# Two-layer graph network on one core: ranking the edges by column sums in chunks of 32 columns, with 16-bit integers

## The chip, the core and the metric
The kernel runs on one core of one Trainium2 chip, in one launch. The metric is device time in microseconds (us): 4761.63 us before the change, the median of three runs (4753.2 to 4763.42). Lower is better.

The engines named below are TensorE (PE, with its weight loads listed as PEld), VectorE (DVE), ScalarE (ACT), GpSimd (POOL) and SyncE (SP). SBUF holds 128 partitions. PSUM is where TensorE writes.

## The reference, cut to what matters
```
edge_index = stack([src, dst])                        # 106250 edges, 6250 nodes
h = relu(layernorm(x));  x = x + GAT(h)               # layer 0, sums over the edges of one src
h = relu(layernorm(x));  x = x + RGCN(h)              # layer 1, sums over the edges of one dst
# GAT:  alpha = softmax over the edges of one src of leaky_relu(s[src] + t[dst])
#       out[n] = sum over edges with src == n of alpha * Wh[dst]
# RGCN: out[n] = sum over edges with dst == n of (h @ W_r[type])[src] / degree(type, dst)
```
Both layers need the edges grouped by node. The kernel groups them by tile of 128 nodes (49 tiles), once by src and once by dst, and then works on groups of 512 slots that belong to one tile.

## The kernel before, in words
**The stages.** One program, in time order: constants and the packing of each edge into a number; a counting pass; the placing tables; the sort loop, with layer norm and the projection of layer 0 woven in; reading the sorted records back; layer 0 over 268 groups; relation products; layer 1 over 268 groups; output. The change touches everything up to the end of the sort loop.

**The data of the sort.** Edges lie as 128 partitions x 832 columns. There are two sorts (by src, by dst), each of 13 batches of 64 columns, so 26 batches (`ALLB`). A batch is `CPB` chunks of `CCOL` columns (4 of 16 before), and `SPB` sub-batches (8 of 8 columns). Within a chunk the edges of one tile get consecutive places in *granules* of 16 slots. A chunk can fill up to `JL` x 128 granules (`JL` = 2 before), and each block of 128 granules is written to DRAM by one indirect DMA of POOL with an addition.

**Counting pass.** For each batch DVE compares the tile numbers with all 49 tile ids (`hot_tiles`, a 49 x 64 one-hot in 16-bit floats) and PE counts it with 8 products against `onerow` (line 678), adding up in PSUM. Then DVE computes layer-norm statistics, and from the counts the bases (lines 498 to 535) and, after a DMA that spreads a table to all partitions, the granules' destinations for both sorts (lines 537 to 543).

**Sort loop, batch i.** DVE builds the one-hot again (`hot_b`), and pair and quad sums of it (`pair_up`, `quad_up`). PE computes each edge's rank: per sub-batch six products (`rank_edges`, lines 695 to 701), read out by ACT (`move_ranks`, line 379), eight times in a batch. DVE multiplies ranks and one-hot (`mask`), adds over the 49 tiles in five halvings and `place`, turns the place into granule and offset (`whole`, `split`, `join`, `narrow`), and for the batch before (k = i - 1) builds the one-hot of granule columns (`hot_columns`), multiplies it with the two halves of the edge value (`put_value`, twice), and builds the one-hot of granule rows (`hot_rows`, four). PE multiplies these column by column (`compaction` of batch i - 2, 64 products), ACT moves the result to a stage buffer (`move_packed`, three buffers) and POOL issues the indirect DMAs (line 344), each after the DMA of two chunks before has landed.

**What sets the order.** Each engine has one written-out list; the waits are on counting semaphores. On PE, batch i is: ranks of i, with layer norm's transposes and the projection of two node tiles between them, then the compaction of i - 2. On DVE the steps of i, i + 1 and i - 1 alternate so that no step waits for the one just ahead of it. ACT keeps PE's order.

Of the kernel before, what the change touches and what calls it, by code (L numbers as in the profile page):

```python
# [19 lines left out]
I32 = mybir.dt.int32  # L20
ALU = mybir.AluOpType
# [12 lines left out]
CCOL = 16  # L34
SUBC = 8
COLS = -(-(ECOL + 1) // BCOL) * BCOL
BATCHES = COLS // BCOL
CPB = BCOL // CCOL
SPB = BCOL // SUBC
CHUNKS = COLS // CCOL  # L40
SUBS = COLS // SUBC
PAIRS = BCOL // 2
GRAN = 16
JL = 2
HI = JL * GRAN
assert SUBS <= P and P * CCOL + TILES * 2 * (GRAN - 1) <= GRAN * JL * P
# [12 lines left out]
MIDDLE = 2048  # L59
# [46 lines left out]
def build(nc, A, out):  # L106
    ctx = ExitStack()
    with ctx:
# [65 lines left out]
        past = [shared([CHUNKS, TILES + 1])]  # L174
        carve.at = max(carve.at, shared.at)
        edge_tile = carve([SORTS, COLS], F16)
        edge_val = carve([SORTS, 2, COLS], F16)
        HOTS = 3
        hot = [carve([TILES, BCOL], F16) for _ in range(HOTS)]
        rank = [carve([TILES, BCOL], F16) for _ in range(2)]  # L180
        pairs = carve([TILES, PAIRS], F16)
        quads = carve([TILES, PAIRS // 4], F16)
        hi_hot = carve([HI, BCOL], F16)
        hi_val = [carve([2, HI, BCOL], F16)]
        zero = Carve(carve.at)([2 * GROUP])
        hi_val.append(carve([2, HI, BCOL], F16))
        lo_hot = [carve([P, CCOL], F16) for _ in range(CPB)]
# [15 lines left out]
        rowid = sbe("rowid", [P, P, CCOL], F16)  # L203
# [6 lines left out]
        same = sbe("same", [P, P], F16)  # L210
        before = sbe("before", [P, P], F16)
# [13 lines left out]
        base = sbe("base", [P, SORTS, TILES], F16)  # L225
        base_f = sbe("base_f", full2)
# [7 lines left out]
        dest_f = sbe("dest_f", [P, CHUNKS, JL])  # L234
        dest = [sbe(f"dest{s}", [P, CHUNKS, JL], I32) for s in range(SORTS)]
        spot = [sbe(f"spot{i}", [P, BCOL], F16) for i in range(2)]
        spot_i = sbe("spot_i", [P, BCOL], I32)
        field_i = sbe("field_i", [P, 3, BCOL], I32)
        field = [sbe(f"field{i}", [P, 2, BCOL], F16) for i in range(2)]
# [4 lines left out]
        with ExitStack() as ps:  # L244
            pT = psum(ps, "pT", [P, 2, P])
            pP = psum(ps, "pP", [P, 512])
            pN = [psum(ps, f"pN{i}", [P, 512]) for i in range(SORTS)]
            pR = [psum(ps, f"pR{i}", [P, 512]) for i in range(2)]
            pC = [psum(ps, f"pC{i}", [P, 512]) for i in range(2)]
# [11 lines left out]
            (hots, paired, quaded, rank_ps, rank_out, masked, halved, placed, fielded, joined, fields, hi_hots, values, lo_hots,  # L261
             compact, staged) = (sem(x) for x in (
                 "hots", "paired", "quaded", "rank_ps", "rank_out", "masked", "halved", "placed", "fielded", "joined", "fields", "hi_hots",
# [8 lines left out]
            with nc.Block() as block:  # L272
# [48 lines left out]
                def _(g):  # L321
# [28 lines left out]
                def _(act):  # L350
# [22 lines left out]
                    def move_ranks(i, q):  # L373
                        n = i * SPB + q
                        act.wait_ge(rank_ps, n + 1)
                        if q == 0 and i >= 2:
                            act.wait_ge(placed, i - 1)
                        c, j = q // 2, q % 2
                        act.activation(rank[i % 2][:, :, c * CCOL + j:(c + 1) * CCOL:2],
                                       pR[n % 2][:, 0:TILES * SUBC].rearrange("p (b k) -> p b k", k=SUBC), ACT.Copy).then_inc(rank_out, 1)  # L380

                    def move_packed(i):
                        act.wait_ge(compact, CPB * (i + 1))
                        if i >= STAGES:
                            for m in range(2):
                                act.wait_ge(scattered[m], 16 * JL * CPB // 2 * (i - STAGES + 1))
                        for j in range(JL):
                            last = act.activation(stage[i % STAGES][:, :, j, :].rearrange("p c (f w) -> p c f w", f=2),  # L388
                                                  pC[i % 2][:, 0:CPB * 2 * HI].rearrange("p (c f j w) -> p j c f w", c=CPB, f=2, j=JL)[:, j], ACT.Copy)
                        last.then_inc(staged, 1)  # L390
                    for i in range(ALLB + 2):
                        tiles = [t for t in range(LN * i, LN * i + LN)]
                        for q in range(SPB):
                            if i < ALLB:
                                move_ranks(i, q)
                            if q % 2 == 1 and q // 2 < LN:
                                t = tiles[q // 2]
                                for lag, fn in ((0, norm), (1, move_hT), (2, move_proj)):
                                    if 0 <= t - lag < TILES:
                                        fn(t - lag)  # L400
                        if i >= 2:
                            move_packed(i - 2)
# [13 lines left out]
                def _(v):  # L416
# [32 lines left out]
                    v.tensor_copy(rowid[:, :, :], iota_i[:, :, None].to_broadcast([P, P, CCOL]))  # L449
                    v.tensor_copy(tileid[:, :, :], iota_i[:, 0:TILES, None].to_broadcast([P, TILES, BCOL]))  # L450
                    v.tensor_single_scalar(chunk_of[:, :], iota_i[:, :], 1, ALU.arith_shift_right)
                    chain(v.tensor_single_scalar(chunk_me[:, :], gid_i[:, 0:1], 1, ALU.arith_shift_right))
                    v.tensor_tensor(same[:, :], chunk_of[:, :], chunk_me[:, 0:1].to_broadcast([P, P]), ALU.is_equal)
# [7 lines left out]
                    v.tensor_copy(edge_tile, ints)  # L461
# [25 lines left out]
                    def hot_tiles(i, slot):  # L487
                        s, cols = batch_columns(i)
                        return v.tensor_tensor(hot[slot], tileid[:, :, :], edge_tile[:, s, None, cols].to_broadcast([P, TILES, BCOL]), ALU.is_equal)

                    for i in range(ALLB):
                        if i >= HOTS:
                            v.wait_ge(hots_counted, i - HOTS + 1)
                        hot_tiles(i, i % HOTS).then_inc(hots_a, 1)
# [3 lines left out]
                    for s in range(SORTS):  # L498
                        v.wait_ge(hots_counted, (s + 1) * BATCHES)
                        with nc.allow_low_precision(reason="whole numbers up to 1024"):  # L500
                            v.tensor_reduce(count16[:, s, :], pN[s][:, 0:TILES * SUBC].rearrange("p (b k) -> p b k", k=SUBC), AX.X, ALU.add).then_inc(counts, 1)

# [18 lines left out]
                    v.scalar_tensor_tensor(base_f[:, :, :], step[:, :, 0, 0:TILES], float(GRAN), upto, ALU.mult, ALU.add)  # L521
# [3 lines left out]
                    v.tensor_tensor(base_f[:, :, :], base_f[:, :, :], chunk_at, ALU.subtract)  # L525
                    chain(v.tensor_scalar(step[:, :, 1, TILES:TILES + 1], gap[:, :, TILES - 1:TILES], -1.0, float(GRANS), ALU.mult, ALU.add))
                    v.tensor_copy(eps[:, :], eps[:, :]).then_inc(steps_ready, 1)
                    v.scalar_tensor_tensor(base[:, :, :], base_f[:, :, :], float(-MIDDLE), off_i[:, :, :], ALU.add, ALU.add).then_inc(steps_ready, 1)
# [8 lines left out]
                    for s in range(SORTS):  # L537
                        v.wait_ge(steps_in, 16 * (s + 1))
                        for j in range(JL):
                            chain(v.scalar_tensor_tensor(past[0], steps[:, :, 0, :], gid[:, j:j + 1], steps[:, :, 1, :], ALU.is_le, ALU.mult))  # L540
                            chain(v.tensor_reduce(dest_f[:, :, j], past[0], AX.X, ALU.add))
                        chain(v.tensor_tensor(dest[s][:, :, :], dest_f[:, :, :], gid[:, None, :].to_broadcast([P, CHUNKS, JL]), ALU.add))
                        v.tensor_copy(eps[:, :], eps[:, :]).then_inc(dests, 1)

                    def hot_b(i):
                        if i >= HOTS:
                            v.wait_ge(rank_ps, (i - HOTS + 1) * SPB)
                        hot_tiles(i, i % HOTS).then_inc(hots, 1)

                    def pair_up(i):  # L550
                        v.wait_ge(hots, i + 1)
                        if i >= 1:
                            v.wait_ge(rank_ps, i * SPB)
                        four = hot[i % HOTS].rearrange("p b (k z i) -> p b k z i", z=2, i=2)
                        v.tensor_tensor(pairs.rearrange("p b (k i) -> p b k i", i=2), four[:, :, :, 0, :], four[:, :, :, 1, :], ALU.add).then_inc(paired, 1)

                    def quad_up(i):
                        v.wait_ge(paired, i + 1)
                        four = pairs.rearrange("p b (c z i) -> p b c z i", z=4, i=2)
# [861 lines left out]
```

## Time and profile before
| | us |
|---|---|
| median of three runs | 4761.63 |
| the profiled execution's own time | 4759.16 |
| its span, first to last instruction | 4757.5 |
| counting pass starts on DVE | 27.9 |
| first one-hot of the sort loop | 154.85 |
| first read-back of the sorted records is issued | 853.05 |

Over the span PE is busy 83%, DVE and POOL 58% each, ACT 29%; the mean granted TensorE clock is 0.824. These are means over stages with different limits, so the change has to be read in the stretch that it touches. In the rows below, "idle before <-X" is the time for which the engine sat idle ahead of a group and who released it; "issue" is time in which it waited for nothing that the profile shows. "PEclk" of a stretch is the granted TensorE clock as a share of 2.4 GHz: 1.00 is 2.4 and 0.50 is 1.2 GHz.

### The profile page before, as it was taken

Reading aid. Unit: us, or ns where it says so; the run is one execution under the profiler, and the core shown is the slowest. Engines: PE = TensorE matmul, PEld = TensorE weight load, DVE = VectorE, ACT = ScalarE, POOL = GpSimd, SP = SyncE. Lnnn points to the kernel's source line nnn. Section 1 sums busy time; section 2 is a strip of 40 time slices with the busy share of each in tenths; the row PEclk is TensorE's granted clock in tenths of the full one; section 3 lists DMA queues with packets and bytes.
Section 4 is the critical chain, followed back from the end, with each engine's and each line's share of the span. In section 5 each row is a group of like instructions: output and inputs, shape, how many; then the busy total and the mean of one; then the engine's idle time right before and its main releaser. Section 6 shows DMA issues by size and latency. Waiting matters only on the chain. (4 is left out here: it accounts for less than half of the span.)

```text
span 4757.5 us, 86560 instructions
## 1 busy us (share of the span) xinstructions
PE 3932.9 (83%) x23728; PEld 3131.7 (66%) x23729; DVE 2776.3 (58%) x7470; ACT 1368.1 (29%) x4239; POOL 2769.7 (58%) x2633
## 2 busy tenths in 40 slices
PE   3488887399999999999729999998877877777776
PEld 1366666399999999999714444445666666666654
DVE  8565665587787787787574444444444444444442
ACT  0222322165565565565402111111111111111110
POOL 0066667377777777777302222223777777777773
PEclk8677766599899899998859999998787777777776
DMA  4112112244444444436732332233433333333368
GB/s 129 30 15 17 17 16 14 79 101 102 101 102 102 100 101 101 101 100 89 83 91 124 130 134 123 123 139 113 101 99 101 97 100 99 100 99 100 99 88 114
DMA packets 188775, 436.94 MB, mean 92 GB/s; under 512 B 81340, under 2 KB 111252, under 8 KB 182420
## 3 DMA queue, kind: packets, MB, share of 16 engines
q0 software_dynamic: 132864, 286.77, 29.8%
q1 hardware_dynamic: 55828, 149.09, 8.3%
q8 instruction: 48, 0.79, 0.1%
q14 instruction: 35, 0.29, 0.0%
HBM read 311.98 MB, written 123.72 MB: 92 GB/s over the span
## 5 line engine op out<-in xcount | busy, mean ns | idle before, releaser
L878 POOL DMA_INDIRECT arena<-wh_table,idx_ring x1072 | 1084.8, 1012 | 403.9 <-issue 314.5
L1297 POOL DMA_INDIRECT arena<-rel_table,idx_ring x1072 | 1085.2, 1012 | 335.8 <-issue 314.0
L1345 PE MATMUL rA<-arena 128*128 128x256 f32 x2144 | 764.3, 519 | 326.5 <-issue 195.4
L1345 PEld LDWEIGHTS rA<-arena 128*128 128x128 f32 x2144 | 532.2, 260 | 436.8 <-issue 282.9
L1252 PE MATMUL qH<-arena,hT 128*128 128x512 f32 x1568 | 688.0, 596 | 0.0
L344 POOL DMA_INDIRECT records<-arena,dest x208 | 421.5, 2027 | 421.9 <-ACT arena L388 353.8
L896 ACT ACTIVATE arena<-arena,expo 128x128 f32<-128x128 bf16 x2144 | 652.4, 390 | 6.2 <-DVE expo L1023 6.2
L956 PE MATMUL pA<-arena 128*128 128x129 f32 x4288 | 608.2, 301 | 0.9 <-ACT arena L896 0.9
L1116 POOL TENSOR_TENSOR inv_deg<-inv_deg,arena 128x16 f32 x268 | 176.0, 657 | 726.6 <-ACT arena L1219 577.8
L1392 DVE TENSOR_TENSOR X<-X,rA 128x256 f32 x268 | 112.8, 421 | 784.0 <-PE rA L1345 782.6
L956 PEld LDWEIGHTS pA<-arena 128*128 128x128 f32 x4288 | 562.6, 212 | 1.1 <-ACT arena L896 1.1
L1252 PEld LDWEIGHTS qH<-arena,hT 128*128 128x128 f32 x1568 | 292.8, 189 | 371.3 <-issue 371.3
L1313 ACT ACTIVATE arena<-rX 128x512 f32<-128x512 bf16 x268 | 160.1, 597 | 1246.6 <-PE rX L1324 1235.9
L1000 DVE TENSOR_REDUCE tile_max<-pX 128x1 f32<-128x512 f32 x536 | 344.8, 685 | 128.1 <-PE pX L945 127.7
L1179 DVE COPY arena<-qH 128x512 f32<-128x512 f32 x196 | 135.2, 690 | 395.8 <-PE qH L1252 395.7
L993 DVE SCALAR_TENSOR_TENSOR arena<-arena,e_rec 128x512 f32<-128x512 bf16 x536 | 346.8, 689 | 0.3 <-issue 0.3
L929 PE MATMUL pS<-SM,arena 128*128 x2144 | 297.8, 261 | 53.1 <-DVE z L980 45.0
L910 ACT ACTIVATE arena<-pM 128x512 f32<-128x512 bf16 x268 | 160.3, 598 | 621.6 <-PE pM L920 621.6
L1334 PE MATMUL rE<-inv_deg,arena 128*128 x2144 | 327.3, 287 | 7.8 <-issue 5.3
L929 PEld LDWEIGHTS pS<-SM,arena 128*128 128x128 f32 x2144 | 285.8, 207 | 63.5 <-issue 61.7
L1334 PEld LDWEIGHTS rE<-inv_deg,arena 128*128 128x128 f32 x2144 | 316.7, 226 | 16.0 <-issue 15.1
L1382 DVE TENSOR_SCALAR arena<-iota,slot_loc,arena 128x128 f32<-128x128 f32 x1072 | 303.5, 359 | 9.2 <-issue 9.1
(224 smaller groups left out, 5517.3 us busy)
## 6 DMA issues: line engine op xcount, KB each, us to landing
rel_table<-arena SPq DMA_DIRECT2D x49, 2048.0 KB, 6.3
arena<-wh_table,idx_ring POOLq DMA_INDIRECT x1072
arena<-rel_table,idx_ring POOLq DMA_INDIRECT x1072
wh_table<-proj SPq DMA_DIRECT2D x49, 130.0 KB, 1.9
arena<-wh_table SPq DMA_DIRECT2D x49, 130.0 KB, 2.0
X<-in_x SPq DMA_DIRECT2D x1, 6144.0 KB
out<-X SPq DMA_DIRECT2D x1, 6144.0 KB
arena<-steps_dram SPq DMA_DIRECT2D x2, 2600.0 KB, 15.1
```

What stands on the lines that cost most here:

```text
L344: g.indirect_dma_start(records[s][n % 2], bass.IndirectOffsetOnAxis(ap=dest[s][:, n % CHUNKS, j:j + 1], axis=0), stage[i % STAGES][:, c, j ...
L878: g.indirect_dma_start(G[sl][:, c, :], None, wh_table, bass.IndirectOffsetOnAxis(ap=idx_ring[sl][:, c:c + 1], axis=0)).then_inc(got[sl], 16)
L896: last = act.activation(weight[k.slot(2)][:, h, c, :], other[k.slot(RING)][:, c, :], ACT.Exp, bias=expo[k.slot(2)][:, c, h:h + 1], scale=-BIG)
L929: last = pe.matmul(to[:, HEADS * c:HEADS * (c + 1)], member[k.slot(MRING)][:, c, :], SM[:, bass.ds(b, 1), first:first + HEADS].rearrange(" ...
L956: last = pe.matmul(pA[sl][:, h * HW:(h + 1) * HW], weight[sl][:, h, c, :], G[k.slot(RING)][:, c, h * HW:(h + 1) * HW], start=(c == 0), sto ...
L993: v.scalar_tensor_tensor(masked[k.slot(2)][:, h, :, :], other[k.slot(RING)], -BIG, e_rec[k.slot(MRING)][:, :, h:h + 1].to_broadcast([P, SU ...
L1000: v.tensor_reduce(tile_max[k.slot(2)][:, h:h + 1], pX[h][:, :, :].rearrange("p c e -> p (c e)"), AX.X, ALU.max).then_inc(reduced, 1)
L1252: last = pe.matmul(pH[j % 4][:, :], h[:, i, :], wr[:, i, j * 512:(j + 1) * 512], start=(i == 0), stop=(i == 1))
L1297: g.indirect_dma_start(G1[sl][:, c, :], None, rel_table, bass.IndirectOffsetOnAxis(ap=idx_ring[sl][:, c:c + 1], axis=0)).then_inc(got1[sl] ...
L1334: last = pe.matmul(qE[sl][:, c * RELS:(c + 1) * RELS], OT1[sl][:, c, :], inv_deg[:, bass.ds(b, 1), :].rearrange("p t r -> p (t r)"), start ...
L1345: last = pe.matmul(qA[sl][:, 0:DIM], W1[sl][:, c, :], G1[k.slot(RING)][:, c, :], start=(c == 0), stop=(c == SUB - 1))
L1382: last = v.tensor_scalar(W1[k.slot(2)][:, c, :], iota[:, :], slot_loc[:, bass.ds(k.v, 1), c], wt[k.slot(2)][:, c:c + 1], ALU.is_equal, ALU ...
```

## The change
- **Chunks of 32 columns.** `CCOL` 16 to 32, `CPB` 4 to 2, `SPB` 8 to 4. A chunk now needs up to 347 granules, so `JL` is 3 (the third DMA covers 92 rows). The one-hot of granule columns is 48 wide (it was 32), and a compaction product has 96 columns (64 before).
- **Column sums.** In the counting pass DVE also adds up the one-hot of a batch over its columns c, c + 4, c + 8, ... in four halvings (`sum_tiles`) and keeps 49 x 4 sums a batch. PE counts and ranks from the sums: 4 products of 49 columns a batch for the count, 3 products of 196 columns for the ranks.
- **Repeats found by comparison.** Two edges of one tile in the same partition and the same column class get their order from `find_twins`: tile numbers are compared with themselves shifted by 4, 8, ... 60 columns, and the hits are added up (15 comparisons and 15 additions over both sorts at once), ahead of the loop. `whole` adds the result.
- **16-bit integers** in the loop for the one-hot, the starts, the ranks and the places.
- **Destinations inside the loop.** They are computed on DVE after batch 0 (first sort) and after batch 10 (second sort), no longer ahead of the loop. The constants of rows are 4096 elements (2048 before).

```diff
-CCOL = 16
-SUBC = 8
+SPB = 4
+CPB = 2
+SUBC = BCOL // SPB
+CCOL = BCOL // CPB
+MAXG = (P * CCOL + TILES * 2 * (GRAN - 1)) // GRAN
+JL = -(-MAXG // P)
+JROWS = [min(P, MAXG + 1 - j * P) for j in range(JL)]
...
-                            for j in range(JL):
-                                g.indirect_dma_start(records[s][n % 2], bass.IndirectOffsetOnAxis(ap=dest[s][:, n % CHUNKS, j:j + 1], axis=0),
-                                                     stage[i % STAGES][:, c, j, :], None, compute_op=ALU.add).then_inc(scattered[n % 2], 16)
+                            for j, rows in enumerate(JROWS):
+                                g.indirect_dma_start(records[s][n % 2], bass.IndirectOffsetOnAxis(ap=dest[s][0:rows, n % CHUNKS, j:j + 1], axis=0),
+                                                     stage[i % STAGES][0:rows, c, j, :], None, compute_op=ALU.add).then_inc(scattered[n % 2], 16)
...
+                    def sum_tiles(i, k):
+                        m = BCOL >> (k + 1)
+                        if k == 0:
+                            v.wait_ge(hots_a, i + 1)
+                            if i:
+                                v.wait_ge(summed, 4 * i)
+                            of = hot[i % HOTS]
+                        else:
+                            v.wait_ge(summed, 4 * i + k)
+                            of = tree[(k - 1) % 2]
+                        to = sums[:, i, :, :] if m == SPB else tree[k % 2][:, :, 0:m]
+                        return v.tensor_tensor(to, of[:, :, 0:m], of[:, :, m:2 * m], ALU.add).then_inc(summed, 1)
...
+                        sum_tiles(i, 0)
+                        if i + 1 < ALLB:
+                            hot_a(i + 1)
+                        for k in range(1, 4):
+                            sum_tiles(i, k)
...
+                    def find_twins(d):
+                        m = BCOL - SPB * d
+                        v.wait_ge(twins, 2 * d - 1)
+                        v.tensor_tensor(equal[:, :, 0:m], edge_tile[:, :, SPB * d:], edge_tile[:, :, 0:m], ALU.is_equal).then_inc(twins, 1)
+                        v.wait_ge(twins, 2 * d)
+                        v.tensor_tensor(twin[:, :, SPB * d:], twin[:, :, SPB * d:], equal[:, :, 0:m], ALU.add).then_inc(twins, 1)
...
-                        v.tensor_tensor(rank[i % 2], rank[i % 2], hot[i % HOTS], ALU.mult).then_inc(masked, 1)
+                        four = [P, TILES, SUBC, SPB]
+                        v.tensor_tensor(rank.rearrange("p b (k c) -> p b k c", c=SPB), hot_w[i % HOTS].rearrange("p b (k c) -> p b k c", c=SPB),
+                                        start[i % 2][:, :, None, :].to_broadcast(four), ALU.mult).then_inc(masked, 1)
...
+                        if i == 0 or i == BATCHES - 3:
+                            destinations(i // 2 and 1)
...
+                        pe.matmul(o, below[:, :], sums[:, i, :, :].rearrange("p b c -> p (b c)"), start=True, stop=False)
+                        for l in range(2):
+                            last = pe.matmul(o, in_batch[:, n:n + 1].to_broadcast([P, P]), bases[:, l * SORTS + s, :, :].rearrange("p b c -> p (b c)"), start=False, stop=(l == 1))
```

On PE, in the sort loop, from the ranks of one batch to its compaction, the list before has this piece, where pR holds ranks, pT and pP belong to layer norm and projection, and the whole piece between two compactions has eight such groups of L695 to L701:

```order
L719 MATMUL pT<-ident,hbuf 128x128 x2
L727 MATMUL pP<-Wx,hT 128x262
L728 MATMUL pP<-Wx,hT 128x262
L729 MATMUL pP<-row,ones_row 128x262
L695 MATMUL pR<-arena,below 128x392
L696 MATMUL pR<-arena,allone 128x49x4
L699 MATMUL pR<-arena,allone 128x49x2 x2
L700 MATMUL pR<-arena,allone 128x196
L701 MATMUL pR<-base,ident 128x392
```

In the changed kernel PE's whole batch, from one compaction (pC) to the next, is this:

```order
L722 MATMUL pC<-arena 128x96 x64
L707 MATMUL pR<-arena,below 128x196
L709 MATMUL pR<-arena,in_batch 128x196 x2
L732 MATMUL pT<-ident,hbuf 128x128 x2
L740 MATMUL pP<-Wx,hT 128x262
L741 MATMUL pP<-Wx,hT 128x262
L742 MATMUL pP<-row,ones_row 128x262
L732 MATMUL pT<-ident,hbuf 128x128 x2
L740 MATMUL pP<-Wx,hT 128x262
L741 MATMUL pP<-Wx,hT 128x262
L742 MATMUL pP<-row,ones_row 128x262
L722 MATMUL pC<-arena 128x96 x64
```

The 48 rank products of a batch became 3, the node tiles' work is the same, and the 64 compaction products are wider.

On DVE, in the counting pass, the list before has this (the arena is the buffer out of which most tiles are cut):

```order
L489 TENSOR_TENSOR arena<-tileid,arena 128x3136 x26
L406 BN_STATS stats<-X 128x6 x49
```

In the changed kernel one batch of the pass is this:

```order
L513 TENSOR_TENSOR arena<-arena 128x1568
L500 TENSOR_TENSOR arena<-tileid,arena 128x3136
L513 TENSOR_TENSOR arena<-arena 128x49x16
L513 TENSOR_TENSOR arena<-arena 128x49x8
L513 TENSOR_TENSOR arena<-arena 128x196
```

Four additions now stand beside each one-hot; the last three follow one another, each waiting for the one ahead.

## Rows read from the trace of the kernel before

**Rows 1.** Busy time by stage: counting, bases, destinations, loop start, loop, its end, last DMAs.
```profile
core 0: us, PE busy (x) PEld busy (x) DVE busy (x) ACT busy (x) POOL busy (x), PEclk, DMA share, GB/s
28.00:73.00 45.00, 39.42 (x202) 18.62 (x203) 44.61 (x28) 0.00 (x0) 0.00 (x0) 1.00 0.19 78
99.00:155.00 56.00, 0.00 (x0) 0.00 (x0) 25.43 (x19) 0.00 (x0) 0.00 (x0) 0.50 0.44 97
205.00:755.00 550.00, 485.59 (x2803) 349.75 (x2802) 340.72 (x500) 161.74 (x390) 347.24 (x168) 0.72 0.19 16
813.00:852.00 39.00, 0.12 (x2) 0.00 (x0) 0.00 (x0) 0.45 (x2) 27.57 (x18) 0.50 0.23 8
```
**Rows 2.** Timeline of PE in one batch: start, us, line, operation.
```profile
469.87 7.96 PE L710 MATMUL pC<-arena 128*128 128x64 f16 x64
494.95 7.92 PE L710 MATMUL pC<-arena 128*128 128x64 f16 x64
502.70 0.50 PE L695 MATMUL pR<-arena,below 128*128 128x392 f16 x1
503.98 0.53 PE L695 MATMUL pR<-arena,below 128*128 128x392 f16 x1
506.99 0.41 PE L719 MATMUL pT<-ident,hbuf 128*128 128x128 f32 x2 [1.50 <-ACT hT L364]
509.01 0.34 PE L695 MATMUL pR<-arena,below 128*128 128x392 f16 x1
509.78 0.33 PE L695 MATMUL pR<-arena,below 128*128 128x392 f16 x1
```
**Rows 3.** The same at the lower clock: one node tile's work.
```profile
481.95 0.66 PE L719 MATMUL pT<-ident,hbuf 128*128 128x128 f32 x2 [1.50 <-ACT hT L364]
485.47 0.51 PE L695 MATMUL pR<-arena,below 128*128 128x392 f16 x1
```
**Rows 4.** Stretches with their granted clock (PEclk): two tiles, then inside one compaction.
```profile
505.90:509.00 3.10, 2.01 (x8) 1.18 (x8) 3.07 (x8) 1.28 (x5) 2.79 (x2) 0.99 0.27 46
481.40:485.40 4.00, 3.45 (x8) 1.96 (x8) 3.93 (x11) 0.74 (x4) 3.70 (x2) 0.50 0.27 37
497.00:498.00 1.00, 1.00 (x11) 1.00 (x10) 1.00 (x2) 0.00 (x0) 0.12 (x1) 1.00 0.34 10
501.00:502.00 1.00, 1.00 (x11) 1.00 (x10) 1.00 (x2) 0.00 (x0) 0.00 (x0) 0.50 0.00 0
```
**Rows 5.** Timeline of DVE in one batch of the loop.
```profile
495.79 1.79 DVE L564 TENSOR_TENSOR arena<-arena 128x3136 f16<-128x3136 f16 x1 [9.35 <-ACT arena L379]
497.50 0.97 DVE L555 TENSOR_TENSOR arena<-arena 128x1568 f16<-128x1568 f16 x1
498.39 0.95 DVE L575 TENSOR_TENSOR arena<-arena 128x1536 f16<-128x1536 f16 x1
504.02 1.22 DVE L618 TENSOR_TENSOR arena<-rowid,field 128x2048 f16<-128x2048 f16 x1
505.16 0.21 DVE L575 TENSOR_TENSOR arena<-arena 128x128 f16<-128x128 f16 x1
```
**Rows 6.** A line from 205 to 755 us: busy, mean ns, idle before.
```profile
L344 POOL DMA_INDIRECT records<-arena,dest x168 | 347.2, 2067 | 394.6 <-ACT arena L388 338.0 <-issue 56.5
```
**Rows 7.** Two lines over the span: ns min/median/max, first and last start.
```profile
L560 DVE TENSOR_TENSOR arena<-arena x26: 495/531/536, 157.7 to 775.3; 128x392 f16<-128x392 f16 x26
L555 DVE TENSOR_TENSOR arena<-arena x26: 966/969/974, 156.7 to 773.5; 128x1568 f16<-128x1568 f16 x26
```
**Rows 8.** Timeline of DVE: counting pass, bases, destinations, first batch.
```profile
35.17 37.53 DVE L489 TENSOR_TENSOR arena<-tileid,arena 128x3136 f16<-128x3136 f16 x22 [0.39 <-PE pN L678]
98.62 0.30 DVE L531 TENSOR_TENSOR tile_of<-group_id,sup_f 128x147 f32<-128x147 f32 x1
111.94 2.93 DVE L540 SCALAR_TENSOR_TENSOR arena<-arena,gid 128x2600 f32<-128x2600 f32 x1 [11.40 <-DMA arena<-steps_dram]
142.77 2.92 DVE L540 SCALAR_TENSOR_TENSOR arena<-arena,gid 128x2600 f32<-128x2600 f32 x1 [18.66 <-DMA arena<-steps_dram]
154.85 1.78 DVE L489 TENSOR_TENSOR arena<-tileid,arena 128x3136 f16<-128x3136 f16 x1
175.41 1.49 DVE L575 TENSOR_TENSOR arena<-arena 128x768 f16<-128x768 f16 x4
176.94 0.19 DVE L580 TENSOR_TENSOR spot<-arena 128x64 f16<-128x64 f16 x1
```
**Rows 9.** Timeline of POOL: DMAs beside an idle and a busy DVE; the last.
```profile
439.92 1.55 POOL L344 DMA_INDIRECT records<-arena,dest  x1 [0.30 <-issue]
446.57 8.73 POOL L344 DMA_INDIRECT records<-arena,dest  x1 [0.30 <-issue]
503.63 4.33 POOL L344 DMA_INDIRECT records<-arena,dest  x1 [6.51 <-ACT arena L388]
508.27 2.58 POOL L344 DMA_INDIRECT records<-arena,dest  x1 [0.30 <-issue]
844.20 1.55 POOL L344 DMA_INDIRECT records<-arena,dest  x1 [0.30 <-issue]
853.05 5.63 SPq L779 DMA_DIRECT2D arena<-records  x12
```

More of the change, by code:

```diff
@@ L233, in build @@
         gid = sbe("gid", [P, JL])
[L234 to L239, printed above, removed]
+        dest_f = carve([CHUNKS, JL])
+        dest = [carve([CHUNKS, JL], I32) for _ in range(SORTS)]
+        spot = sbe("spot", [P, BCOL], I16)
+        spot_i = carve([BCOL], I32)
+        field_i = carve([3, BCOL], I32)
+        field = [carve([2, BCOL], F16) for _ in range(2)]
         STAGES = 3
@@ L382, in move_packed @@
                     def move_packed(i):
-                        act.wait_ge(compact, CPB * (i + 1))
+                        act.wait_ge(compact, 2 * (i + 1))
                         if i >= STAGES:
                             for m in range(2):
[L386 to L389, printed above, removed]
+                                act.wait_ge(scattered[m], 16 * JL * (i - STAGES + 1))
@@ L390, in move_packed @@
+                        for c in range(CPB):
+                            last = act.activation(stage[i % STAGES][:, c, :, :].rearrange("p j (f w) -> p j f w", f=2),
+                                                  pC[i % 2][c][:, 0:2 * HI].rearrange("p (f j w) -> p j f w", f=2, j=JL), ACT.Copy)
                         last.then_inc(staged, 1)
                     for i in range(ALLB + 2):
[L392 to L400, printed above, removed]
+                        if i < ALLB:
+                            move_ranks(i)
@@ L401, in _ @@
+                        for t in range(LN * i, LN * i + LN):
+                            for lag, fn in ((0, norm), (1, move_hT), (2, move_proj)):
+                                if 0 <= t - lag < TILES:
+                                    fn(t - lag)
                         if i >= 2:
@@ L538, in _, with destinations @@
+                    v.memset(twin, 0.0).then_inc(twins, 1)
+                    for d in range(1, SUBC):
+                        find_twins(d)
+                    def destinations(s):
                         v.wait_ge(steps_in, 16 * (s + 1))
                         for j in range(JL):
-                            chain(v.scalar_tensor_tensor(past[0], steps[:, :, 0, :], gid[:, j:j + 1], steps[:, :, 1, :], ALU.is_le, ALU.mult))
-                            chain(v.tensor_reduce(dest_f[:, :, j], past[0], AX.X, ALU.add))
@@ L545, in hot_b, with mask @@
                     def hot_b(i):
[L546 to L550, printed above, removed]
+                        hot_tiles(i, hot_w[i % HOTS]).then_inc(hots, 1)
+                    def mask(i):
                         v.wait_ge(hots, i + 1)
[L552 to L555, printed above, removed]
@@ L557, in quad_up @@
[L557 to L564 removed]
+                        v.wait_ge(rank_out, i + 1)
@@ L625, in _ @@
                         now, old, ahead = i < ALLB, 0 <= k, i + 1 < ALLB
+                        if now:
+                            mask(i)
                         if ahead:
@@ new lines, in compaction @@
+                    def compaction(i):
+                        pe.wait_ge(values, 2 * i + 2)
+                        if i >= 2:
+                            pe.wait_ge(staged, i - 1)
+                        n = BCOL // 2
+                        for h in range(2):
+                            pe.wait_ge(lo_hots, 2 * i + h + 1)
+                            for c in range(CPB):
+                                for t in range(n):
+                                    if t % SPB // 2 == c:
+                                        last = pe.matmul(pC[i % 2][c][:, 0:2 * HI].rearrange("p (f h) -> p f h", f=2), lo_hot[h][:, :, t],
+                                                         hi_val[i % 2][:, :, :, h * n + t], start=(h == 0 and t == c * SPB // 2),
+                                                         stop=(h == 1 and t // SPB == n // SPB - 1 and t % 2 == 1))
+                            last.then_inc(compact, 1)
```

221 lines of the change are left out of this document (95 added, 126 removed).

## The prediction
> **What bounds the kernel now.** I read the page's slices first, then a table of busy time by stage, then one batch of the sort loop on each engine. The reader is to see in the table [rows 1] that the stages have different limits. In the counting pass (28 to 73 us) DVE is busy 44.6 of 45 us and PE works in its shadow. Ahead of the loop (99 to 155) only DVE works, 25.4 of 56 us, and waits for a DMA for the rest, 11.40 and 18.66 us [rows 8]. In the loop (205 to 755) PE is busy 485.6 of 550 us, DVE only 340.7 and POOL 347.2. At its end (813 to 852) POOL alone is left. In one batch [rows 2] the compaction starts at 469.87 and again at 494.95, so a batch takes 25.1 us, and PE sets it: DVE waits 9.35 us of it for the ranks [rows 5], and POOL waits for packed data (338 us in the loop, [rows 6]). Everything after the read-back at 853.05 [rows 9] has the same code in both kernels; I carry it over unchanged. So the question is when that read-back is issued.
>
> **Prices from rows.** A DVE operation on two 16-bit tensors takes, start to start, 1.71 us for 3136 elements, 0.89 for 1568 and 1.14 for 2048 [rows 5]: 0.07 us + 0.52 ns an element. One that the next waits for costs more: the four halvings from 175.41 to 176.94 [rows 8] hold 1472 elements and take 1.53 us, so 0.19 us + 0.52 ns an element.
>
> **Constants.** `rowid` doubles to 4096 elements, and there are four small additions. An estimate from the same price: 1.6 us.
>
> **Counting pass, longer.** Per batch: 1568 elements 0.89, one-hot 1.71, then 784, 392 and 196 elements in a chain, 0.60 + 0.39 + 0.29. That is 3.88 us a batch, 100.9 for 26; now 22 take 37.5 [rows 8], so 26 take 44.3. This costs 56.6 us, all on the path, as DVE has no gap there. PE's 104 small products hide under it as 208 larger ones do now.
>
> A row speaks against the small additions: 392 elements in runs of 2 took 531 ns where 0.15 us + 0.52 ns an element, which fits L555, gives 354 [rows 7]. Slowed in the same way, the two last additions would cost 0.2 us a batch more, 5 us in all. The new runs are 16, 8 and 4 elements long, and I take nothing. The Trainium skill, "SBUF — State Buffer", the note on cachelines in its section "Door 1: The DMA port swizzle", says that a step to a new 16-byte line costs unless the line is hit at least twice. By that rule, the trace agrees on L560 (one pair from each line) and the new runs go at full rate.
>
> **Bases, twins, destinations.** Bases: +1 us. Of the stretch from 98.62 to 154.85 [rows 8] the group tables stay, 1.8 us; the two waits and 24 us of DVE go. In their place stand 15 comparisons and 15 additions, 12480 elements in each kind, chained: 2 x 12480 x 0.52 ns + 30 x 0.19 + a memset = 19.2 us. The loop starts at 154.85 + 1.6 + 56.6 + 1.0 - (56.2 - 1.8 - 19.2) = 179 us, 24 later. A sort's destinations become 3 x (1300 + 1300) elements; by half the 2.93 us of a 2600-element pass [rows 8] that is 9.6 us a sort, now inside the loop. The first stands bare, as nothing is packed yet; of the second I count half. The table's first copy lands under the twins, the second under ten batches.
>
> **One batch of the loop.** Three engines have to be worked out.
>
> DVE: mask 1.71, one-hot 1.71, halvings 0.87 + 0.47 + 0.27 + 0.17 and a chained last 0.26, granule columns and two values of 3072 elements 3 x 1.67, two row one-hots of 4096 elements 2 x 2.20, the small steps (place to narrow, now partly chained) 1.55: 16.4 us, if 16-bit integers run as 16-bit floats do. No row shows a 16-bit integer. The bounds are the rate of [rows 5] and that of 4-byte work, 2600 elements in 2.93 us [rows 8], 1.07 ns an element: mask, one-hot and halvings then cost 4.8 us more, 21.2. I take the fast end, as both formats have two bytes.
>
> PE: 45 of the 48 rank products go. One sub-batch of six takes 1.28 us (502.70 to 503.98) or 0.77 (509.01 to 509.78). A node tile's work takes 2.02 us at 2.4 GHz (506.99 to 509.01) and 3.52 at 1.2 (481.95 to 485.47) [rows 2 to 4]. The compaction takes 7.9 us, 124 ns a product, and as many products start in a microsecond at 1.00 as at 0.50 [rows 4]. For 96 columns instead of 64 the bounds are 124 and 1.5 x 124 = 186 ns; as the weight load keeps its 128 columns and the clock makes no difference, I take near the low end, 130 ns: 8.3 us. The three rank products and ACT's chain ahead of the first tile (packed move, starts, norm, hT) come to about 2.0 us, an estimate from the wait of 1.50 that shows now [rows 2]; between the tiles 0.7. Sum: 8.3 + 2.0 + 0.7 + two tiles: 15.0 us at the high clock, 18.0 at the low. The loop's mean clock is 0.72 [rows 1].
>
> POOL: 6 DMAs a batch instead of 8. One beside an idle DVE takes 1.55 us, and 0.30 lie between two; beside a busy one 2.58 or 4.33, once 8.73 [rows 9]. The loop's mean is 2.07 [rows 6] with DVE busy 62%, so 0.52 extra; at a full DVE 0.84, with operations 1.4 times as long about 1.1. A batch is 6 x (1.85 + 0.84 to 1.1) = 16.1 to 17.7 us.
>
> Three engines within 2 us of each other wait for one another. I take 18.2 us a batch: over DVE's floor of 16.4, at PE's low-clock 18.0, and a little for the waits.
>
> **The sum.** Loop start 179; first one-hot 1.8, batch 0 chained 7.3, first destinations 9.6: 198. Then 25 batches x 18.2 = 455: 653. Second destinations 5, DVE's extra round for the last batch 9.5, the rest of its compaction and ACT's move 5: 672. POOL's last DMAs, with some 6 us of backlog: 5 x 1.85 + 6 = 15 to the last start, then 8.85 as now (844.20 to 853.05 [rows 9]): 696. That is 157 us ahead of 853. The profiled execution took 4759.2; 4759 - 157 = 4602, and the median stands 2 us above it. Prediction: 4604 us, 3.3% faster.
>
> **Rivals.**
> 1. *The integers run at the 4-byte rate.* DVE's batch is 21.2 us and sets the pace at about 21.5: 25 x 3.3 = 82 later, 4686. For: no row shows a 16-bit integer. Against: the width is the same.
> 2. *PE stays the bound.* If a product grows with its columns (186 ns, 11.9 us) and the clock stays at 1.2 GHz, PE's batch is 11.9 + 2.7 + 7.0 = 21.6: 25 x 3.4 = 85 later, 4689. For: the stretch 99 to 155, in which PE did nothing, ran at 0.50 [rows 1], and PE has less to do. Against: 124 ns at either clock.
> 3. *POOL starves: slower than before.* DVE would have almost no gap. If a DMA only gets on while DVE rests, a batch is 16.4 + 6 x 1.85 = 27.5 us: 25 x 9.3 = 232 later, 4836, 75 over before. It decides from 18.2 + 157/25 = 24.5 us a batch on, a mean extra of 2.2 us a DMA. For: 8.73 us beside a DVE without gaps [rows 9]. Against: the 2.58 beside an equally full one, and that a full stage makes DVE wait, which frees POOL. The Trainium skill, "SBUF — State Buffer", section "Who interferes with whom", has a DVE instruction with two SBUF inputs block a GpSimd instruction that reads SBUF, by an exclusive lock held for the instruction. By that rule, the trace agrees: each row over 1.55 us is of a time when DVE works on two SBUF inputs.
> 4. *Nothing moves*, where two of these together make about 24.5 us a batch: 4760.
>
> **How the numbers follow.** Forecast 0.70 (a batch of 16.5 to 20 us and 10 us for the rest: 4552 to 4659), rival 1 0.13, rival 2 0.10, rival 3 0.05, rival 4 0.02. The 8-in-10 range reaches over the first two rivals: 4552 to 4692. What a measurement of this kernel can tell from no change is about 0.2%, 10 us. Faster 0.93, same 0.02, slower 0.05.
>
> **What would show it.** Right: the counting pass some 57 us longer with DVE full; twins in 19 us; the loop's first one-hot near 179; compactions about 18 us apart and 8 to 9 us long; DVE over 85% busy in the loop; 156 DMAs with a mean near 2.6 us; the read-back near 696 and the rest as long as before. Wrong: a 3136-element integer product at 3.4 us (rival 1), a compaction near 12 us (2), a DVE that waits for compactions while POOL's DMAs are over 4 us (3), or a later stage that is longer.

## The result, and the profile after

The changed kernel takes 4647.49 us (median of four runs, 4645.06 to 4666.41) against 4760.89 for the kernel before on the same chip (four runs): a ratio of 0.9775, with a 95% interval of 0.9755 to 0.9795. It is 2.3% faster, where 3.3% was forecast: 4604 us was predicted, 43 us less, and the time lies inside the range of 4552 to 4692. The profiled run took 4645.06 us, its span is 4643.4.

The stages, in the table of busy time; its lines and columns are as in [rows 1]:

```profile
core 0: us, PE busy (x) PEld busy (x) DVE busy (x) ACT busy (x) POOL busy (x), PEclk, DMA share, GB/s
29.00:132.00 103.00, 8.75 (x100) 5.43 (x100) 98.46 (x132) 0.00 (x0) 0.00 (x0) 1.00 0.09 35
205.00:600.00 395.00, 361.44 (x1555) 256.06 (x1556) 321.01 (x374) 58.33 (x204) 254.53 (x108) 1.00 0.16 18
```

The counting pass is 103 us of full DVE with PE nearly idle. In the loop PE is still the busiest engine, 361 of 395 us (92%), and DVE has 81%. For the prediction's batch, bound by three engines at once, DVE would have been at 90%.

Landmarks on DVE and SP (start, us, line, operation). L500 is the one-hot of tile numbers, L593 the mask, L582 to L583 a sort's destinations, L789 the read-back of the records:

```profile
29.25 1.78 DVE L500 TENSOR_TENSOR arena<-tileid,arena 128x3136 f16<-128x3136 f16 x1
132.01 16.09 DVE L414 BATCH_NORM_STATS2 stats<-X 128x6 f32<-128x256 f32 x49
160.96 0.97 DVE L572 TENSOR_TENSOR arena<-arena 128x1560 f16<-128x1560 f16 x1
179.76 1.79 DVE L500 TENSOR_TENSOR arena<-tileid,arena 128x3136 int16<-128x3136 f16 x1
181.59 1.79 DVE L593 TENSOR_TENSOR arena<-arena 128x3136 int16<-128x3136 int16 x1
188.85 1.57 DVE L582 SCALAR_TENSOR_TENSOR arena<-arena,gid 128x1300 f32<-128x1300 f32 x1
198.44 1.78 DVE L593 TENSOR_TENSOR arena<-arena 128x3136 int16<-128x3136 int16 x1
214.48 1.78 DVE L593 TENSOR_TENSOR arena<-arena 128x3136 int16<-128x3136 int16 x1
688.02 1.78 DVE L593 TENSOR_TENSOR arena<-arena 128x3136 int16<-128x3136 int16 x1
743.74 5.69 SPq L789 DMA_DIRECT2D arena<-records  x12
```

The loop begins at 179.76 (179 forecast). The row at 181.59 settles rival 1: 3136 16-bit integers take 1.79 us, what 16-bit floats take in [rows 5]. Between 198.44 and 214.48 DVE works through a batch without a wait, 16.04 us. The read-back moves from 853.05 [rows 9] to 743.74, 109 us earlier, where 157 was forecast.

One batch on PE (L722 is the compaction, L707 and L709 the rank products, L732 to L742 a node tile's work), then two waits of DVE for it:

```profile
448.11 11.62 PE L722 MATMUL pC<-arena 128*128 128x96 f16 x64
459.55 0.34 PE L707 MATMUL pR<-arena,below 128*128 128x196 f16 x1
461.50 0.66 PE L732 MATMUL pT<-ident,hbuf 128*128 128x128 f32 x2 [1.28 <-ACT hT L378]
463.86 1.24 PE L742 MATMUL pP<-row,ones_row 1*128 1x262 f32 x2
465.02 0.69 PE L732 MATMUL pT<-ident,hbuf 128*128 128x128 f32 x2
468.91 11.11 PE L722 MATMUL pC<-arena 128*128 128x96 f16 x64
454.08 2.29 DVE L647 TENSOR_TENSOR arena<-rowid,arena 128x4096 f16<-128x4096 f16 x1 [1.08 <-PE pC L722]
459.77 2.29 DVE L647 TENSOR_TENSOR arena<-rowid,arena 128x4096 f16<-128x4096 f16 x1 [2.60 <-PE pC L722]
```

The batch is 20.80 us (468.91 - 448.11), the next one 20.28, in turn: 20.54 on the mean, where 18.2 was forecast. The compaction takes 11.62 or 11.11 us, 178 ns for each of its 64 products of 96 columns; before, 64 columns took 124 ns [rows 2]. A node tile takes 3.52 us (461.50 to 465.02), the duration of the low clock [rows 3], in every batch. DVE cannot write its next one-hot of rows (L647) until the compaction has read the last.

The clock column says 1.00 for this stretch, and that is misleading: the first change of clock recorded in this trace lies beyond the sort, near 831 us, and the column shows full speed up to it. The products' own durations show 1.2 GHz from the first node tile on (L742, the bias product of two node tiles, takes 1.24 us, and 0.70 where the clock is up); experiment e5_clock shows the same durations with 0.50 beside them.

After the read-back the program takes 3899.7 us (4643.4 - 743.74), before 3904.4 (4757.5 - 853.05). The same kernel on another chip took 3929.2 (e12_after), so these 5 us are no finding.

### The profile page after: what moved, and what is told of

Same layout as the page of the kernel before. It is cut to its first block and busy times, and to the rows that moved or that the text cites. A ratio compares the mean times of both kernels' runs of the same rounds, so it can differ in the third digit from the quotient of the medians.

```text
span 4643.4 us, 83815 instructions
## 1 busy us (share of the span) xinstructions
PE 3838.4 (83%) x22454; PEld 3069.4 (66%) x22455; DVE 2857.9 (62%) x7508; ACT 1256.5 (27%) x4057; POOL 2704.9 (58%) x2581
## 5 line engine op out<-in xcount | busy, mean ns | idle before, releaser
L1355 PE MATMUL rA<-arena 128*128 128x256 f32 x2144 | 774.5, 524 | 308.0 <-issue 164.9
L358 POOL DMA_INDIRECT records<-arena x156 | 358.6, 2299 | 379.4 <-ACT arena L399 333.4
```

Source lines behind the costliest of these rows:

```text
L1355: last = pe.matmul(qA[sl][:, 0:DIM], W1[sl][:, c, :], G1[k.slot(RING)][:, c, :], start=(c == 0), stop=(c == SUB - 1))
```

## The experiments

Two questions were open: why a product takes 178 ns where 130 was taken, and what the low clock costs. The compaction reads both operands in a scattered way. Its moving operand `hi_val[:, :, :, t]` steps from column to column by 128 bytes (64 edges of 2 bytes), its weights `lo_hot[:, :, t]` by 64. Theory M says that the moving read sets the time, W that the weights' read does.

**e1_moving.** The columns of two neighbouring edges lie side by side, so the moving operand steps by 4 bytes. DVE does the same elements in another order.

```
-hi_hot = carve([HI, BCOL], F16)
+hi_hot = carve([BCOL // 2, HI, 2], F16)
-hi_val.append(carve([2, HI, BCOL], F16))
+hi_val.append(carve([2, BCOL // 2, HI, 2], F16))
-    hi_val[i % 2][:, :, :, h * n + t], start=...
+    hi_val[i % 2][:, :, (h * n + t) // 2, :, t % 2], start=...
```

> Only the layout of the values (hi_val) and of the granule-column one-hot is changed: two neighbouring columns lie side by side, so a compaction product reads its 96 moving elements at a step of 4 bytes instead of 128. DVE's operations keep their sizes. Theory M (a product's time is set by reading the moving operand, 16 ns + 1.69 ns a column, from 124 ns for 64 and 178 ns for 96): a product falls from 178 to at most 110 ns, the compaction from 11.35 to under 7.2 us, PE's batch from 20.5 to about 16.3, and DVE and POOL take over at about 17 us: time near 4560. Theory W (the weights' read at a step of 64 bytes sets it): 178 ns stays, time near 4645. Theory C (the low clock sets it, 0.83 ns a column): 178 stays.

Measured: 4541.4 us (before on this chip: 4759.75). The loop by busy time, and one compaction on PE:

```profile
205.00:600.00 395.00, 230.79 (x1969) 176.29 (x1969) 391.01 (x463) 67.10 (x254) 329.33 (x139) 0.80 0.21 23
462.92 2.75 PE L725 MATMUL pC<-arena 128*128 128x96 f16 x32 [4.64 <-DVE arena L650]
465.83 2.65 PE L725 MATMUL pC<-arena 128*128 128x96 f16 x32 [0.16 <-DVE arena L650]
478.97 2.74 PE L725 MATMUL pC<-arena 128*128 128x96 f16 x32 [4.44 <-DVE arena L650]
481.87 2.22 PE L725 MATMUL pC<-arena 128*128 128x96 f16 x32 [0.16 <-DVE arena L650]
481.90:483.90 2.00, 2.00 (x32) 2.00 (x33) 1.97 (x4) 0.00 (x0) 1.70 (x2) 1.00 0.05 1
233.26 4.28 PE L725 MATMUL pC<-arena 128*128 128x96 f16 x64
641.80 5.75 SPq L792 DMA_DIRECT2D arena<-records  x12
```

The batch is 16.04 us (462.92 to 478.97, give or take a hundredth), DVE's own. Half a compaction takes 2.7 us, 85 ns a product, at the low clock (0.50 from 479.00 to 481.60). The half at 481.87 ran with the granted clock at 1.00 and took 2.22 us, 69 ns a product, and the whole compaction at 233.26 took 67. So a product with the short step follows the clock in part. The bound has changed hands: DVE is busy 391 of 395 us, PE 231, and PE now waits 4.6 us for DVE (L650). The clock column stands at 0.80 on the mean, a little too high, as it also shows 1.00 at 221.23, where the bias product takes 1.24 us. The read-back comes 102 us earlier than in the changed kernel. M holds.

**e2_weights.** The weights alone in pairs, a step of 4 bytes for 64.

```
-lo_hot = [carve([P, BCOL // 2], F16) for _ in range(2)]
+lo_hot = [carve([BCOL // 4, P, 2], F16) for _ in range(2)]
-    lo_hot[h][:, :, t],
+    lo_hot[h][:, t // 2, :, t % 2],
```

> Only the layout of the granule-row one-hot (lo_hot) is changed: the 128 weights of a product are read at a step of 4 bytes instead of 64. Theory M: a product stays at 170 to 178 ns, the batch at 20.5 us, the time near 4643 (2 us less constants, as the 4096-element table goes). Theory W: a product falls to at most 110 ns and the time to about 4560.

Measured: 4652.69 us. One batch on PE:

```profile
459.99 10.71 PE L724 MATMUL pC<-arena 128*128 128x96 f16 x64
479.88 10.38 PE L724 MATMUL pC<-arena 128*128 128x96 f16 x62
727.38 5.52 SPq L791 DMA_DIRECT2D arena<-records  x12
```

167 ns a product for 178, and 19.9 us a batch: the weights' step is worth 11 ns. W is out. The read-back is 16 us earlier, but the part after it was 24 us longer in this run, so the total does not show it.

**e3_both.** Both edits together.

> Both layouts at once. Theory M: as the moving layout alone, perhaps a little below, 4540 to 4570, with DVE over 95% busy in the loop and a batch of 16.5 to 17.5 us. The rival that POOL starves beside a full DVE: its DMAs rise to a mean of over 3 us, DVE waits for compactions and the batch is over 19 us, time over 4610.

Measured: 4547.76 us (4543.88 to 4553.76), ratio to before 0.9555 (0.9527 to 0.9583).

```profile
205.00:600.00 395.00, 223.64 (x1969) 167.61 (x1969) 390.38 (x463) 67.16 (x254) 329.88 (x140) 0.77 0.21 23
232.16 2.98 PE L727 MATMUL pC<-arena 128*128 128x96 f16 x64
461.31 2.72 PE L727 MATMUL pC<-arena 128*128 128x96 f16 x32 [2.67 <-DVE arena L651]
464.22 1.80 PE L727 MATMUL pC<-arena 128*128 128x96 f16 x32 [0.19 <-DVE arena L651]
L358 POOL DMA_INDIRECT records<-arena x140 | 330.6, 2362 | 267.7 <-ACT arena L399 225.1 <-issue 42.6
```

The first half of a compaction, at a granted clock of 0.50, still takes 85 ns a product. In the second half the clock rises (0.85 on the mean), and a product takes 56 ns. The compaction at 232.16, with bias products of 0.70 us ahead of it and behind it, takes 47 ns a product, where e1_moving took 67. So the weights' step counts once the moving read is cheap and the clock is up. The batch stays 16.04: DVE sets it. The last row is POOL's: beside a DVE that is 99% busy a DMA takes 2.36 us, and POOL still waits 225 us for packed data. Rival 3, the starving POOL, is out.

**e4_narrow.** Does the time go with the columns? Of 64 products 62 leave out the third block of 16, so 64 columns are read instead of 96, and the edges of that block are lost.

```
+w = HI if h == 0 and t == c * SPB // 2 else 32
-    hi_val[i % 2][:, :, :, h * n + t], start=...
+    hi_val[i % 2][:, :, 0:w, h * n + t], start=...
```

> The changed kernel, but 62 of the 64 compaction products of a batch leave out the third block of 16 granule columns, so they have 64 columns instead of 96 and edges of the third block are lost. All else stays, the weights' step of 64 bytes too. Theory M: 124 ns a product, compaction 8.0 us, batch 17.2 us, time about 4645 - 25 x 3.3 = 4563. Theory W: 178 ns and 4645. Theory C: 178 - 27 = 151 ns, compaction 9.7 us, time about 4602.

```profile
464.81 7.79 PE L723 MATMUL pC<-arena 128*128 128x96 f16 x64
481.77 8.33 PE L723 MATMUL pC<-arena 128*128 128x96 f16 x64
668.33 5.66 SPq L790 DMA_DIRECT2D arena<-records  x12
```

(The label gives the form of the first product.) 122 to 130 ns a product, as in [rows 2], and batches of 17.0 (464.81 to 481.77) and 17.5 us: about (178 - 124) / 32 = 1.7 ns a column. Theory C, in which the low clock sets the 178 ns, gives 151 here and is out. The read-back came 75 us earlier (82 expected). The total, 4625.39 us, was expected at 4563: the part after the read-back took 3955.4 us on the changed records, which no theory had counted.

**e5_clock.** The clock: 20 spare products of 392 columns in each counting batch and two groups of 110 ahead of the loop keep PE at work.

```
+def fill(n):
+    for _ in range(n):
+        pe.matmul(pP[:, 0:392]..., allone[:, :], tileid[:, :, 0:8], start=True, stop=True)
```

> The changed kernel with TensorE kept at work ahead of the loop: 20 products of 392 columns into an unused bank for each batch of the counting pass, 110 after it and 110 ahead of the loop, on a constant, so nothing waits for them. It asks what the clock costs. Theory K (in the changed kernel TensorE runs all the loop at 1.2 GHz because the counting pass no longer works it; a node tile's work takes 3.52 us, as the rows at 0.50 of the kernel before): with the clock up, tiles take 2.02 us each, the compaction keeps its 11.1 to 11.6 us (bound by the step of its moving read, not by the clock), the batch is 17.5 us and the time near 4570. If the clock falls back in the loop after some batches, part of it: 4600 to 4640. Rival: the compaction follows the clock, then it falls too, below 9 us, and the batch to DVE's 16.0 to 16.4.

Measured: 4661.74 us (before on this chip: 4780.96), ratio 0.975, as without them (one run of each). Two stretches ahead of the loop and the loop; then a bias product of two node tiles on PE:

```profile
33.00:156.00 123.00, 112.33 (x728) 63.21 (x726) 117.43 (x245) 0.34 (x1) 0.00 (x0) 1.00 0.04 16
163.00:187.00 24.00, 21.18 (x122) 12.45 (x120) 22.90 (x35) 3.99 (x12) 0.00 (x0) 1.00 0.10 23
205.00:600.00 395.00, 361.11 (x1553) 256.07 (x1554) 320.52 (x374) 58.34 (x204) 254.45 (x108) 0.50 0.17 18
186.16 0.70 PE L748 MATMUL pP<-row,ones_row 1*128 1x262 f32 x2
189.51 1.24 PE L748 MATMUL pP<-row,ones_row 1*128 1x262 f32 x2
469.23 11.12 PE L728 MATMUL pC<-arena 128*128 128x96 f16 x64
```

The clock was up to 187 us, fell there (0.70 to 1.24 us for the same product), while PE had little to do until the first destinations were written, and stayed at 0.50 for the 395 us shown, although PE was busy 91% of them. The compaction takes as long as in the changed kernel, to a hundredth. So the changed kernel too ran at the low clock; and a warm start does not help, as the clock is down again before the first compaction and the loop does not bring it back.

**e8_before_pairs.** The same two layouts in the kernel before: is the gain the change's, or only a way round a slow product?

```
-hi_val = [carve([2, HI, BCOL], F16)]
+hi_val = [carve([2, BCOL // 2, HI, 2], F16)]
-lo_hot = [carve([P, CCOL], F16) for _ in range(CPB)]
+lo_hot = [carve([CCOL // 2, P, 2], F16) for _ in range(CPB)]
```

> The kernel before, with only the layout of both compaction operands changed (neighbouring columns side by side, so both are read at a step of 4 bytes). Theory M: its product falls from 124 to about 80 ns, the compaction from 7.9 to 5.1 us, PE's batch from 25.1 to 22.3, the time to about 4760 - 27 x 2.8 = 4684. If the read's step did not matter for 64 columns (the weight load sets the 124 ns): no change.

Measured: 4722.61 us against 4780.96, 1.2% faster (one run of each). PE and DVE around one mask:

```profile
205.00:600.00 395.00, 297.94 (x2168) 182.93 (x2166) 262.72 (x388) 126.46 (x305) 244.58 (x131) 0.68 0.21 17
475.52 2.17 PE L717 MATMUL pC<-arena 128*128 128x64 f16 x64
356.57 1.79 DVE L566 TENSOR_TENSOR arena<-arena 128x3136 f16<-128x3136 f16 x1 [8.45 <-ACT arena L380]
360.59 0.34 PE L702 MATMUL pR<-arena,below 128*128 128x392 f16 x1 [2.69 <-DVE arena L562]
```

The compaction fell from 7.9 to 2.17 us, 34 ns a product, but the batch only from 25.0 to 23.2, on the mean of 24 batches from mask to mask (22.3 expected); the read-back came at 804.03, 49 us earlier. A ring has taken over: DVE's mask waits 8.45 us for ACT's moves of the ranks, the ranks wait for PE, and PE's first rank product now waits for DVE's quad sums (L562). This ring runs through the rank products, of which the change removes 45 of 48; with them gone, the cheap compaction is worth 4.5 us a batch instead of 1.8.

**e9_run4 and e10_run8.** How far apart may columns lie? e3_both with runs of four and of eight neighbouring edges: a step of 8 bytes, two columns in 16 bytes, and of 16, one in 16.

```
-hi_val.append(carve([2, BCOL // 2, HI, 2], F16))
+hi_val.append(carve([2, BCOL // 4, HI, 4], F16))   # e10: BCOL // 8, HI, 8
```

> As the run with both layouts, but the values lie in runs of 4 columns: the moving operand is read at a step of 8 bytes, 2 elements from each 16-byte line (weights at 4 bytes). If the line rule holds (a new line costs unless it is hit twice): 70 to 90 ns a product and 4540 to 4555, as with pairs. If the cost grows with the step itself: between, 100 to 120 ns, still under DVE's cover, time within 10 us of pairs.

> The same with runs of 8 columns: a step of 16 bytes, one element from each line. Line rule: as slow as the step of 128 bytes, 167 ns a product as with only the weights changed, compaction 10.7 us, batch 19.9 us, time about 4645. If the step itself counts: 16 bytes is far nearer to 4 than to 128, so under 120 ns and DVE's 16.0 us a batch, 4545.

Measured: 4564.86 us and 4661.48, 0.955 and 0.975 of the kernel before on this chip (4780.96). A compaction of e9_run4, whose batch stays at DVE's 16.04 us:

```profile
462.99 5.89 PE L729 MATMUL pC<-arena 128*128 128x96 f16 x64 [1.10 <-DVE arena L653]
```

And of e10_run8, whose batch is 20.4 us:

```profile
467.63 11.25 PE L729 MATMUL pC<-arena 128*128 128x96 f16 x64
```

92 ns a product at 8 bytes, 176 at 16, and 167 at 128 (e2_weights, the same weights), all at the low clock, at which pairs took 85. A step of 128 bytes is no slower than one of 16; below 16, the step matters. The Trainium skill, "SBUF — State Buffer", the note on cachelines in "Door 1: The DMA port swizzle", wants two or more hits in a 16-byte line. By that rule, the trace agrees on 8 against 16 bytes. The prediction used this very note, for DVE's runs, and did not lay it against PE's operand.

**e11_fill.** Price of the clock: e5_clock with four more spare products in every batch of the loop.

```
+if i >= 1:
+    pe.wait_ge(rank_out, i)
+    fill(4, pR[(i + 1) % 2])
```

> The changed kernel with the products ahead of the loop of the earlier clock run, and in the loop four more of 392 columns after each batch's rank products, into a bank that nobody reads then; they fall into the 1.3 us in which TensorE waits for ScalarE. Open is what the low clock costs the changed kernel. If more columns in the loop keep TensorE at 2.4 GHz: node tiles 2.02 us, batch near 17.5 us, time about 75 us under the changed kernel on this chip. If the clock still falls when TensorE waits for the first destinations and stays down: batch 20.5 to 20.9 us and no gain.

Measured: 4645.02 us (the changed kernel on this chip: 4668.68), read-back at 718.11. One turn of the ring, its stretch in the table and its products:

```profile
467.00:474.00 7.00, 6.74 (x25) 3.82 (x24) 6.84 (x6) 3.15 (x11) 5.60 (x3) 0.76 0.26 42
455.98 11.11 PE L729 MATMUL pC<-arena 128*128 128x96 f16 x64
470.80 0.70 PE L749 MATMUL pP<-row,ones_row 1*128 1x262 f32 x2
473.83 11.61 PE L729 MATMUL pC<-arena 128*128 128x96 f16 x64
473.83:477.00 3.17, 3.17 (x19) 2.71 (x19) 3.17 (x4) 0.00 (x0) 2.87 (x2) 1.00 0.22 8
```

In this batch the clock rises during the first tile, and it lasts 17.85 us; in the changed kernel a batch with the same compaction of 11.11 us takes 20.28. The compaction is the same 11.1 or 11.6 us throughout: from 473.83 to 477.00, at a granted clock of 1.00, 19 of its products start, and 19 start in the first 3.17 us of the changed kernel's compaction at 448.11, at the low clock. So the low clock costs nothing in the compaction. The rest of PE's batch takes 9.36 us at the low clock (459.55 to 468.91 in the changed kernel) and 6.14 at the high one (e1_moving, 227.12 to 233.26): 3.2 us a batch, most of it in the node tiles. The fill brings back 28 us of it (read-back 745.72 in e12_after).

**e12_after and e13_moving.** The changed kernel and e1_moving on that same chip, timed in rounds.

> The changed kernel again, beside the others on one chip: 0.975 to 0.979 of the kernel before, batch 20.5 us.

> The changed kernel with the values in pairs of columns, timed: 0.952 to 0.958 of the kernel before, a batch of 16.04 us, set by DVE; the same within 5 us as both layouts together, since DVE covers the rest.

Measured: 4668.68 us, ratio 0.9770 (0.9750 to 0.9791), with the same batches; and 4564.88 us, ratio 0.9560 (0.9540 to 0.9579). e13_moving beats both kernels, by 4.4% and 2.2%, and equals e3_both within the intervals: once DVE sets the pace, cheaper weights buy nothing here.

**e14_two_dmas.** Is POOL late once DVE is full? e3_both without the third DMA of each chunk, whose records are lost.

```
-for j, rows in enumerate(JROWS):
+for j, rows in enumerate(JROWS[0:2]):
```

> Both layouts, and POOL leaves out the third DMA of each chunk (those records are lost): 104 DMAs instead of 156. If POOL's queue is not on the path beside a full DVE, the batch stays at 16.04 us and only the end shortens, by 2 to 4 DMAs, 4 to 8 us. If POOL holds DVE back (the rival of a starving POOL), the batch falls below 16 us and DVE's operations get shorter.

Measured: 4626.33 us, the later stages longer on other records. POOL's line in the loop, and the read-back:

```profile
L358 POOL DMA_INDIRECT records<-arena x94 | 188.3, 2003 | 410.9 <-ACT arena L399 381.3 <-issue 28.9 <-DMA records<-arena 0.6
636.86 5.60 SPq L794 DMA_DIRECT2D arena<-records  x12
```

A third of POOL's work gone changes the batch by nothing and the read-back by 3.2 us (640.08 in e3_both), where 4 to 8 were expected. DVE's mask takes 1.786 us in both runs. POOL is not on the path, nor does it hold DVE back.

## Why the prediction came out as it did, step by step

- **Constants and counting pass.** First one-hot 1.35 us later (1.6 forecast). The pass lasts from 29.25 to 132.01, 102.8 us and 58.1 more than before, against 56.6; nothing of PE shows under it. Right.
- **Bases, twins, loop start.** Twins 160.18 to 179.76, 19.6 us with the memset (19.2), and the loop starts at 179.76 (179). Right.
- **Destinations.** 188.85 to 198.44: 9.6 us, as forecast. Right.
- **DVE's batch, integers.** 16.04 us (16.4) at the fast rate. Right.
- **POOL.** A mean of 2.36 us a DMA in the loop (2.4 to 2.65 by its own terms), not on the path. The size is near, its reason is not borne out: the extra time was to grow with DVE's busy share, but the mean is 2.36 us beside a DVE that is 81% busy and 2.36 beside one that is 99% busy (e3_both), and 2.00 in e14_two_dmas, also at 99%.
- **PE's batch.** Here the step failed. The product was bounded at 124 and 186 ns and taken at 130, with the reason that the weight load keeps its 128 columns and the clock makes no difference. It measured 178, near the other end. The reason named the wrong operand: what takes the time is the read of the moving one, and it grows with its columns. That the clock makes no difference fits a slow read as well as it fits a weight load, so it told nothing between them. The term is 11.2 us (448.11 to 459.55 is 11.44, 468.91 to 479.83 is 10.92) against 8.3, 2.9 too little.
- **The clock.** The forecast took the low-clock 18.0 for PE, and rightly so; the rest of PE's batch came to 9.4 us (1.95 and 7.41) where 9.7 was taken.
- **The sum.** From the mask of batch 1 (198.44) to that of batch 25 (688.02) 24 batches take 489.6 us, 20.4 on the mean, as the first takes only 16.04. Forecast were 24 x 18.2 and 5 for the second destinations, 442. The second destinations are 9.6 us of DVE (from 400.51) and cost nothing, since PE sets the pace: the four batches around them (380.24 to 462.37) take 82.1 us, as long as four others. From 688.02 to the read-back 55.7 us pass, where 56 were forecast. So the read-back is 48 us late; less the 5 us of the later stages, that is the 43 us missed.
- **Luck.** The 0.70 went to a batch of 16.5 to 20 us and a time of 4552 to 4659. The time lies inside, the batch does not: at 20.4 it is some 10 us too long over the loop, and the second destinations and the later stages, 5 us each, made up for it.

The mechanism was that of rival 2, which had a chance of 0.10: product and clock were its two conditions, and its 21.6 us a batch stands nearer to 20.54 than the forecast's 18.2. Its 4689 us was too slow by 1.2 us a batch, by the 5 us of the second destinations and by the 5 us of the later stages.

## What to carry to other kernels

Price a product by what its operands cost to read, for each operand apart: a moving operand with one 16-bit element in each 16 bytes took 1.7 ns more for each column here (178 ns for 96), and with two or four in 16 bytes 96 columns took 92 ns or less. Where a product's time does not follow the clock, suspect the read, and scale it with the columns. Such a layout can be mended on the writer's side: pairs cost DVE nothing and gave 2.2% here. But look first which engine is next, as in the kernel before the same mending of both operands gave 1.2%, as a ring of waits took over.

## What the runs showed of the hardware

- A product of 96 columns whose moving operand steps by 16 bytes or more takes 167 to 178 ns, and as many start at a granted clock of 1.00 as at the low clock (19 in 3.17 us, e11_fill); of 64 columns, 122 to 130. At a step of 8 bytes 96 columns take 92 ns at the low clock. At 4 bytes they take 85 at the low clock, and at the high one 67 with weights 64 bytes apart and 47 with weights 4 bytes apart (e3_both); 64 columns then take 34 (e8_before_pairs, granted clock 1.00).
- PE counted as 91% busy with such products does not bring the clock up: it stood at 0.50 through the loop of e5_clock. With the same loop's compactions made short, PE is busy 58% and the clock goes up for part of each batch, 0.80 on the mean of the column (e1_moving). Why it is so, no run here shows.
- The clock column reads 1.00 ahead of the first recorded change. The duration of a known product (0.70 or 1.24 us for the bias pair) tells the level.
- A DMA of POOL takes 1.55 us beside an idle DVE [rows 9]. In the loop the mean is 2.36 us, beside a DVE that is 81% busy (the changed kernel) and beside one that is 99% busy (e3_both) alike.
